# Four layers in two streams: release of second weights, place of the second half's norms, and emptying of rows

## The chip, the cores and the metric

The kernel runs on one core of a Trainium2 chip. The metric is device microseconds (us) of that core, from launch to end. TensorE multiplies matrices, VectorE and ScalarE work elementwise, GpSimd issues indirect DMAs here, and SyncE issues nearly all other DMAs. Each engine takes its instructions strictly in the order written for it and stands still when the next one's semaphore has not been reached.

## The reference

Eight batches of 512 tokens with 128 features pass through four residual blocks, each after a layernorm: a feed-forward layer with experts, an attention, and so on. The change lies in the first expert layer, which in the reference is

```
scores = xf @ gate_w + gate_b            # 24 experts
top_val, top_idx = lax.top_k(scores, 2)
prob = softmax(top_val)
h = gelu(xf @ w1e + b1e)                 # 128 -> 512, for each expert
y = h @ w2e + b2e                        # 512 -> 128
out += combine[:, e] * y
x = x + 0.5 * out
```

It is used twice with the same weights (rounds 0 and 1); a smaller layer with 8 experts of width 256 is used twice after it (rounds 2 and 3), with a linear attention in front of round 1 and a causal one in front of round 3. Only the two best experts of a token are computed by the kernel.

## The kernel before

The eight batches form two **streams** of four. In each round a stream's tokens are ranked by expert, their rows are scattered to a memory in DRAM that is grouped by expert in tiles of 128 rows, each tile is multiplied with its expert's weights, and the results are gathered back. In rounds 0 and 1 a stream's batches are ranked in two **halves** of two batches. While one stream's experts keep TensorE busy, the other stream does its norms, scores and attention.

The order of every engine's list is not written by hand: `Plan` is a small scheduler that runs when the program is built. Each step (an event `Ev(kind, stream, round, index)`) takes slots from pools (8 PSUM banks, 10 raw buffers, 7 buffers of second weights, 4 fetched groups, and so on), waits for marks of other steps, and is placed on its engines with costs from the table `work`. Where two steps are ready the rank decides. The engines' lists come out of that, and `paces` adds to GpSimd's list the TensorE steps that its DMAs have to let go first.

The steps at the start, with their lines in the profile:

- `w1_0`, `w1_1` (SyncE, L2164): the 24 first weights of the large layer and 4 pairs of the small one are loaded into raw buffers. The raw buffers are the memories `hid` (3) and `second` (7).
- `split_0`, `split_1`: TensorE cuts a row off each loaded part into a bank (L1229, L1230), ScalarE makes its high half-precision part (L1555), VectorE its low part (L1656). 28 parts in all.
- `norm_g` (VectorE, L1669 to L1704; the statistics of two batches are taken together), `turn_g` (TensorE transposes L1216, ScalarE copy L1483, rows to send L1489 and L1712), `score` (TensorE L1240, VectorE L1723).
- `r_top`, `r_rank`, `r_slot`, `r_page` (VectorE L1766 to L1859, one matmul group L1270): the two best experts of each token of a half and the slots of its rows. `r_slot` ends with L1835, which writes `slot_index`. `r_end`, `r_send` name each tile's expert (L1871 to L1882).
- `scatter` (GpSimd, L2096): 16 indirect DMAs for a half, 128 rows each. `zero` (SyncE, L2171) empties that memory beforehand.
- `fetch` (SyncE, L2207): 4 tiles back, transposed. `bring` (SyncE, L2194): one tile's second weights, 256 KB, into one of 7 buffers. `ystore` (L2219): results out.
- `l1` (TensorE L1399 to L1401, ScalarE L1571) and `l2` (L1418, L1421): first and second product of one tile, a **unit**; a stream has 56 units in round 0.
- `empties` (VectorE, L1639): rows 64 to 127 of several bias and selection tables are set to zero.

A `bring` that is the first user of its buffer waits in SyncE's program until VectorE has split all 28 parts:

```
if old:
    y.wait_ge(*expert_out[old.s].after(Ev("l2", *old[1:])))
else:
    y.wait_ge(*w1_low.after_all(w1_splits))
```

and in the plan all brings wait for the mark "split", set after the last part. The second half's norms of round 0 wait for the mark "placed", set when VectorE has finished `r_slot` of the first half.

Of the kernel before, what the change touches and what calls it, by code (L numbers as in the profile page):

```python
# [183 lines left out]
def copied(kib):  # L184

    return [(SY, 0.45, 0.0), (DMA, kib / 250, 2.0)]


def work(ev):
# [12 lines left out]
        "split_1": [[(PE, 1.2, 0.2), (SC, 0.7, 0.1), (VE, 0.8, 0.1)]],  # L202
        "zeros": [[(GP, 0.5, 0.1)]], "empties": [[(VE, 3.0, 0.1)]], "zero": ev.kind == "zero" and [copied(290 * len(zeroed_groups(ev)[1]))],
        "norm_a": [[(VE, 4.0, 0.1)]], "norm_g": [[(VE, 4.0 if ev.p else 1.15 if ev.i % 2 else 5.4, 0.1)]],
# [75 lines left out]
class Plan:  # L280
# [3 lines left out]
    def __init__(self):  # L284
# [6 lines left out]
        self.turned, self.second, self.hid, self.y = Pool(4), Pool(7), Pool(3), Pool(2)  # L291
        self.tensor = Pool(1)
        self.now, self.count, self.events, self.done, self.waiting, self.kept = 0.0, 0, [], set(), [], STREAMS
        for rank, steps in [((-1,), self.prepare())] + [((s,), self.stream(s)) for s in range(STREAMS)]:
# [150 lines left out]
    def prepare(self):  # L445
# [6 lines left out]
        def part(n):  # L452

            ev = W1_PARTS[n]
            yield Take(self.raw, [ev], 1)
            yield from self.stage(*ev)
            yield Await(["bias"])
            yield from self.stage("split" + ev.kind[2:], 0, 0, ev.i, {PE: lambda: self.give(self.raw, ev)})
            self.mark(("split", n))
# [23 lines left out]
        for b in range(SB):  # L483
            self.spawn(load("load_x", 1, b), rank)
        self.spawn(self.zeros(), rank)
        yield Await([("split", len(W1_PARTS) // 2)])
        self.spawn(load("load_select"), rank)
        yield Await([("split", n) for n in range(len(W1_PARTS))])
        self.mark("split")
        self.open_set(BIAS_SET)  # L490
# [55 lines left out]
    def gate(self, s, p, b):  # L546
# [11 lines left out]
        if layer is L1:  # L558
            self.spawn(shared(), (2 * p + s, 1, b))
        yield from self.stage("score", s, p, b, read)  # L560

    def combine(self, s, p, b):
# [56 lines left out]
    def part(self, s, p, q):  # L619

        if p == 0 and not first_part(p, q):
            yield Await([("placed", s, p, q - 1)])
        yield Join([self.batch(s, p, b) for b in of_part(p, q)])
        yield from self.ranked(self.places(s, p, q), (2 * p + s, 1 if p else 0, q))

    def places(self, s, p, q):
# [13 lines left out]
        def ranked():  # L640
            self.give(self.banks, (Ev("r_rank", s, p, q), 0))
            self.mark(("placed", s, p, q))
            if layer is L0:
                self.give(self.sets, user)
# [30 lines left out]
    def experts(self, s, p, team):  # L675
# [21 lines left out]
        def brings():  # L697
            yield Await(["split"])
            for unit in units:
                if unit % (LOAD_GROUPS * per_group) == units[0] % (LOAD_GROUPS * per_group):  # L700
                    yield from self.stage("regs", s, p, unit // per_group)
                ev = Ev("bring", s, p, unit)
                yield Take(self.second, [ev], layer.unit)
                self.spawn(bring(unit), rank)

# [149 lines left out]
def macaron_program(nc, x_in, w_in, bias_in, const_in, half_in, w1_0, w2_0, w1_1, w2_1, x_out):  # L855
    with ExitStack() as ctx:
# [345 lines left out]
        def tensor_program():  # L1202
# [180 lines left out]
            def layer1(ev):  # L1383
# [6 lines left out]
                t.wait_ge(*fetch_landed[plan.turned.at[rows]].after(rows))  # L1390
                t.wait_ge(*w1_low.after_all(w1_splits))
                t.wait_ge(select_loaded[layer], 16)
                bank_free(ev)
# [225 lines left out]
        def vector_program():  # L1619
# [16 lines left out]
            def empty_rows(ev):  # L1636

                for mem in (select_cut, w1_last, bias[:, :], first_select, selects_of(L0), selects_of(L1)):
                    m = v.do.memset(mem[BIAS_ROWS:P], 0.0)  # L1639
                m.then_inc(rows_empty.sem, 1)  # L1640
# [489 lines left out]
        def sync_program():  # L2130
# [52 lines left out]
            def bring_second(ev, expert):  # L2183
# [6 lines left out]
                else:  # L2190
                    y.wait_ge(*w1_low.after_all(w1_splits))
                for j in range(layer.unit):
# [154 lines left out]
```

## Time and profile before

| | us |
|---|---|
| median of 3 runs | 1080.23 |
| lowest and highest | 1077.62, 1081.27 |
| profiled execution, its own time | 1089.5 |
| its span, first to last instruction | 1088.2 |
| TensorE busy in the span | 919.6 |
| VectorE, ScalarE, GpSimd busy | 565.9, 486.3, 494.1 |

The profiled execution is one run with the recorder on, 9.3 us above the median of the runs without it; 1.3 us of it lie outside the span. Times below count from the start of the span. TensorE is the busiest engine with 85% of the span, but the share is low in the first slices (about 90 us) and at the end, where other engines and the loads set the pace. The granted clock of TensorE is shown beside its busy time: 1.00 is 2.4 GHz, 0.50 is 1.2 GHz.

### The profile page before, as it was taken

Reading aid. Unit: us, or ns where it says so; the run is one execution under the profiler, and the core shown is the slowest. Engines: PE = TensorE matmul, PEld = TensorE weight load, DVE = VectorE, ACT = ScalarE, POOL = GpSimd, SP = SyncE. Lnnn points to the kernel's source line nnn. Section 1 sums busy time; section 2 is a strip of 40 time slices with the busy share of each in tenths; the row PEclk is TensorE's granted clock in tenths of the full one; section 3 lists DMA queues with packets and bytes.
Section 4 is the critical chain, followed back from the end, with each engine's and each line's share of the span. In section 5 each row is a group of like instructions: output and inputs, shape, how many; then the busy total and the mean of one; then the engine's idle time right before and its main releaser. Section 6 shows DMA issues by size and latency. Waiting matters only on the chain.

```text
span 1088.2 us, 26668 instructions
## 1 busy us (share of the span) xinstructions
PE 919.6 (85%) x8696; PEld 799.1 (73%) x8696; DVE 565.9 (52%) x2218; ACT 486.3 (45%) x816; POOL 494.1 (45%) x519
## 2 busy tenths in 40 slices
PE   3768998998999489899899998996989989996680
PEld 2327897986888467788888898883867767885680
DVE  7787500064865165855047400688484897772022
ACT  3334442457645167635344544451525455662240
POOL 0451073271034770053372643677715654357666
PEclk9887998999999799999998999897999999998895
DMA  9666999985576684577894699945755545657993
GB/s 300 221 172 190 290 326 252 258 214 122 127 189 194 161 192 96 127 204 202 215 256 126 198 276 234 235 112 147 150 143 130 158 90 156 134 131 193 222 246 84
DMA packets 280223, 203.33 MB, mean 187 GB/s; under 512 B 146144, under 2 KB 233568, under 8 KB 279968
## 3 DMA queue, kind: packets, MB, share of 16 engines
q1 hardware_dynamic: 263712, 168.04, 61.0%
q0 software_dynamic: 16384, 33.59, 10.9%
q8 instruction: 81, 1.33, 0.5%
q14 instruction: 46, 0.38, 0.1%
HBM read 115.56 MB, written 58.72 MB: 160 GB/s over the span
## 4 chain that ended last, share of the span: by engine, by line
PE 51%; DVE 15%; DMA 11%; POOL 8%; issue 7%; ACT 5%; SPq 2%; POOLq 0%; DVEq 0%; ACTq 0%
PE bank L1421 17%; PE bank L1399 5%; POOL got L2116 4%; PE bank L1401 4%; PE bank L1400 4%; PE bank L1287 4%; POOL rows L2096 3%; DMA turned<-rows 3%; DMA got<-y_l,slot_index 3%; PE bank L1240 2%; PE bank L1259 2%; PE bank L1216 2%; PE bank L1418 2%; DMA rows<-rows_sent,slot_index 2%; PE bank L1249 1%
## 5 line engine op out<-in xcount | busy, mean ns | idle before, releaser
L2096 POOL DMA_INDIRECT rows<-rows_sent,slot_index x256 | 248.9, 972 | 371.4 <-issue 206.7
L1421 PE MATMUL bank<-second,hid 128*128 128x128 f32 x2560 | 372.5, 288 | 0.0
L2116 POOL DMA_INDIRECT got<-y_l,slot_index x256 | 244.2, 954 | 217.0 <-issue 67.2
L1421 PEld LDWEIGHTS bank<-second,hid 128*128 128x128 f32 x2560 | 327.1, 196 | 3.4 <-issue 1.7
L1571 ACT ACTIVATE hid<-bank 128x512 f32<-128x512 f32 x320 | 190.5, 598 | 308.4 <-PE bank L1401 291.8
L1399 PE MATMUL bank<-turned,blocks_l 128*128 128x128 f16 x1280 | 244.4, 225 | 57.2 <-DMA turned<-rows 43.8
L1915 DVE SCALAR_TENSOR_TENSOR x_res<-got,share,x_res 128x128 f32<-128x128 f32 x256 | 77.3, 348 | 336.1 <-DMA got<-y_l,slot_index 333.7
L1401 PE MATMUL bank<-turned,blocks_l 128*128 128x128 f16 x1280 | 244.5, 225 | 0.0
L1400 PE MATMUL bank<-turned,blocks_l 128*128 128x128 f16 x1280 | 243.6, 224 | 0.0
L1399 PEld LDWEIGHTS bank<-turned,blocks_l 128*128 x1280 | 128.7, 101 | 73.1 <-issue 69.9
L1400 PEld LDWEIGHTS bank<-turned,blocks_l 128*128 x1280 | 128.6, 100 | 7.5 <-issue 4.5
L1401 PEld LDWEIGHTS bank<-turned,blocks_l 128*128 x1280 | 128.2, 100 | 1.7
L1418 PE MATMUL bank<-bias,blocks_l 128*128 128x128 f16 x416 | 92.7, 223 | 16.4 <-ACT hid L1571 7.5
L1581 ACT ACTIVATE y<-bank 128x512 f32<-128x512 f32 x104 | 62.1, 597 | 80.1 <-PE bank L1421 79.6
L1216 PE MATMUL bank<-const,xn 128*128 128x128 f32 x168 | 28.8, 300 | 42.7 <-DVE xn L1704 41.5
L1418 PEld LDWEIGHTS bank<-bias,blocks_l 128*128 x416 | 41.9, 101 | 23.7 <-issue 21.3
L1216 PEld LDWEIGHTS bank<-const,xn 128*128 128x128 f32 x168 | 20.3, 152 | 48.9 <-DVE xn L1704 45.6
L1287 PE MATMUL bank<-xt,weights 128*128 128x512 f32 x104 | 52.6, 645 | 0.7 <-ACT xt L1483 0.7
L1483 ACT ACTIVATE xt<-bank 128x512 f32<-128x512 f32 x42 | 25.1, 597 | 52.7 <-PE bank L1216 52.4
L1704 DVE TENSOR_SCALAR xn<-x_res,norm 128x128 f32<-128x128 f32 x168 | 46.8, 352 | 1.5
L1669 DVE BATCH_NORM_STATS2 norm<-x_res 128x6 f32<-128x128 f32 x192 | 41.2, 278 | 2.0 <-DMA x_res<-in_x_dram 1.1
L1287 PEld LDWEIGHTS bank<-xt,weights 128*128 128x128 f32 x104 | 20.3, 210 | 20.6 <-issue 19.3
(205 smaller groups left out, 1201.1 us busy)
## 6 DMA issues: line engine op xcount, KB each, us to landing
second<-in_w_dram SPq DMA_DIRECT2D x243, 256.0 KB, 5.5
y_l<-y SPq DMA_DIRECT2D x104, 256.0 KB
second<-in_w_dram SPq DMA_DIRECT2D x192, 128.0 KB
rows<-rows_sent,slot_index POOLq DMA_INDIRECT x256
got<-y_l,slot_index POOLq DMA_INDIRECT x256
rows<-set SPq DMA_DIRECT2D x1, 3584.0 KB, 16.8
rows<-set SPq DMA_DIRECT2D x7, 512.0 KB, 5.3
rows<-set SPq DMA_DIRECT2D x2, 1536.0 KB, 10.8
```

The lines of the kernel that those rows point to most:

```text
L1216: m = t.do.transpose(bk[:, at], xn[:, at], ccol("ident"))
L1287: t.do.matmul(bank_of(ev, j)[:, :], wcol(mat), xt, start=True, stop=True).then_inc(attn_made[ev.s].sem, 1)
L1399: t.do.matmul(out, high[:, at], xh, start=True, stop=False)
L1400: t.do.matmul(out, high[:, at], xl, start=False, stop=False)
L1401: m = t.do.matmul(out, low[:, at], xh, start=False, stop=True)
L1418: t.do.matmul(out, select, bcol("b2_0" if layer is L0 else "b2_1"), start=True, stop=False)
L1421: m = t.do.matmul(out, hid[:, at], second[:, at], start=False, stop=(c == C - 1))
L1571: m = a.do.activation(hid, hb[:, :], ACT.Gelu, scale=1 / (X_SCALE * W_SCALE))
L1581: a.do.activation(y_mem[plan.y.at[ev]], ob[:, :], ACT.Copy).then_inc(y_copied[ev.s].sem, 1)
L1915: m = v.do.scalar_tensor_tensor(x[:, t, :], rows[:, col:col + D], S[:, k, t:t + 1], x[:, t, :], ALU.mult, ALU.add)
L2096: d = g.do.indirect_dma_start(rows_dram[s][team], at, rows[:, 2 * D * i:2 * D * i + 2 * D], None)
L2116: d = g.do.indirect_dma_start(got_mem[slot][:, col:col + D], None, y_dram[layer][s][layer.team(ev.i)], at)
```

## The change

Three things, all in the plan of the start and the waits that belong to them:

1. A `bring` that first uses a buffer waits for the last split that read this buffer as a raw buffer, on TensorE, and no longer for all splits on VectorE. In the plan the brings may begin when the last part has got its raw buffer (mark "loaded").
2. The second half of round 0 begins when the first half's scores are done on VectorE ("scored"), not after its `r_slot` ("placed").
3. `empties` is cut in two: the two selections inside `blocks` are emptied by a second step that is ranked behind the splits, and `l1` waits for it.

```diff
-        "zeros": [[(GP, 0.5, 0.1)]], "empties": [[(VE, 3.0, 0.1)]], ...
+        "zeros": [[(GP, 0.5, 0.1)]], "empties": [[(VE, 1.4, 0.1)]], ...
...
             yield Take(self.raw, [ev], 1)
+            self.last_raw[self.raw.at[ev]] = ev
+            self.mark(("taken", n))
+
+            def read():
+                self.give(self.raw, ev)
+                self.mark(("raw", ev))
+
             yield from self.stage(*ev)
             yield Await(["bias"])
-            yield from self.stage("split" + ev.kind[2:], 0, 0, ev.i, {PE: lambda: self.give(self.raw, ev)})
+            yield from self.stage("split" + ev.kind[2:], 0, 0, ev.i, {PE: read})
...
+        self.spawn(self.stage("empties", 0, 0, 1), (0, 2, len(W1_PARTS)))
         yield Await([("split", len(W1_PARTS) // 2)])
         self.spawn(load("load_select"), rank)
+        yield Await([("taken", len(W1_PARTS) - 1)])
+        self.mark("loaded")
         yield Await([("split", n) for n in range(len(W1_PARTS))])
-        self.mark("split")
...
         yield from self.stage("score", s, p, b, read)
+        self.mark(("scored", s, p, b))
...
         if p == 0 and not first_part(p, q):
-            yield Await([("placed", s, p, q - 1)])
+            yield Await([("scored", s, p, b) for b in of_part(p, q - 1)])
...
         def brings():
-            yield Await(["split"])
+            yield Await(["loaded"])
...
                 yield Take(self.second, [ev], layer.unit)
+                if self.second.before[ev] is None:
+                    yield Await([("raw", self.last_raw[self.hid.n + self.second.at[ev]])])
...
                 t.wait_ge(*w1_low.after_all(w1_splits))
+                t.wait_ge(*rows_empty.after(Ev("empties", 0, 0, 1)))
...
-                for mem in (select_cut, w1_last, bias[:, :], first_select, selects_of(L0), selects_of(L1)):
+                for mem in (selects_of(L0), selects_of(L1)) if ev.i else (select_cut, w1_last, bias[:, :], first_select):
...
                 else:
-                    y.wait_ge(*w1_low.after_all(w1_splits))
+                    y.wait_ge(*w1_part.after(split_of(plan.last_raw[plan.hid.n + slot])))
```

Lines of the changed kernel stand 13 or 14 below those of before from there on. The lists of the engines change only near the start; from the middle of the first stream's experts in round 0 on they are the same.

**VectorE, statistics of the first stream's second half.** Before, behind the first half's slots and the third split:

```order
L1834 TENSOR_REDUCE route_l<-set 128x8
L1835 CAST slot_index<-route_l 128x8
L1656 SCALAR_TENSOR_TENSOR blocks_l<-bank,blocks_l 128x512
L1669 BN_STATS norm<-x_res 128x6 x8
L1672 BN_AGGR norm<-norm 128x2 x8
```

Now, behind the first half's second pick:

```order
L1783 TENSOR_REDUCE route_l<-set 128x8
L1784 TENSOR_TENSOR set<-const,route_l 128x192
L1683 BN_STATS norm<-x_res 128x6 x8
L1686 BN_AGGR norm<-norm 128x2 x8
L1688 TENSOR_SCALAR norm<-norm 128x8
```

The norms have moved ahead of the ranking and of every split; the second half's `r_slot` has thereby moved from behind the 15th split to behind the 6th.

**TensorE, just ahead of the first expert.** In the first row the tile's expert is read, L1216 and L1240 (now L1229 and L1253) are transposes and scores of the second stream's first two batches. Before:

```order
L1373 TENSOR_LOAD tile_expert
L1216 MATMUL bank<-const,xn 128x128 x8
L1240 MATMUL bank<-const,xt 128x24 x8
L1399 ISA
L1399 MATMUL bank<-turned,blocks_l 128x128
```

Now:

```order
L1386 TENSOR_LOAD tile_expert
L1229 MATMUL bank<-const,xn 128x128 x4
L1253 MATMUL bank<-const,xt 128x24 x4
L1229 MATMUL bank<-const,xn 128x128 x4
L1253 MATMUL bank<-const,xt 128x24 x4
L1413 ISA
L1413 MATMUL bank<-turned,blocks_l 128x128
```

The two batches now go one after the other, where both transposes had stood ahead of both scores. The experts still come behind them.

**SyncE, the second stream's first fetch** (`rows1` is the second stream's memory, `rows0` the first's; in brackets the semaphores that are waited for). Before, behind the store of group 8 and ahead of the bring of unit 43:

```order
L2219 DMA y_l00_0<-y 128x4x128 [waits y_copied0]
L2207 DMA_TRANSPOSE turned<-rows1_0 128x2x512 [waits scattered1_0,scattered1_1,hidden_made0,scattered1_2,scattered1_3]
L2194 ISA [waits expert_out0]
L2194 DMA second<-in_w2_0_dram 128x512
L2207 DMA_TRANSPOSE turned<-rows0_0 128x2x512 [waits hidden_made0]
```

Now, behind the store of group 9 and the bring of unit 47:

```order
L2233 DMA y_l00_0<-y 128x4x128 [waits y_copied0]
L2192 TENSOR_LOAD tile_expert0
L2208 ISA [waits expert_out0]
L2208 DMA second<-in_w2_0_dram 128x512
L2221 DMA_TRANSPOSE turned<-rows1_0 128x2x512 [waits scattered1_0,scattered1_1,hidden_made0,scattered1_2,scattered1_3]
```

The fetch that waits for the second stream's scatters has moved behind five brings (units 43 to 47); the first stream's own fetches stand one group earlier than before.

## Rows read from the trace of the kernel before

**Rows 1.** The page, part 4: shares of the chain that ended last, by engine.

```profile
PE 51%; DVE 15%; DMA 11%; POOL 8%; issue 7%; ACT 5%; SPq 2%; POOLq 0%; DVEq 0%; ACTq 0%
```

**Rows 2.** Waits of VectorE from 25 to 77.1 us: total us, times, longest.

```profile
DVE scores L1723 <- PE bank L1240: 3.0, 2, 2.6
DVE tile_expert L1881 <- PE bank L1279: 1.6, 1, 1.6
DVE blocks_l L1656 <- ACT blocks_l L1555: 1.1, 1, 1.1
```

**Rows 3.** Timeline of VectorE: start, us, instructions, idle before in brackets.

```profile
3.63 1.88 DVE L1639 MEMSET blocks_l<- 64x1536 uint32 x2 [0.27 <-issue]
6.60 1.64 DVE L1669 BATCH_NORM_STATS2 norm<-x_res 128x6 f32<-128x128 f32 x8 [1.10 <-DMA x_res<-in_x_dram]
...
77.12 1.63 DVE L1669 BATCH_NORM_STATS2 norm<-x_res 128x6 f32<-128x128 f32 x8
```

**Rows 4.** Timeline of TensorE and ScalarE around the first expert, 82 to 92 us.

```profile
82.58 2.14 PE L1216 MATMUL bank<-const,xn 128*128 128x128 f32 x8 [7.70 <-DVE xn L1704]
84.51 3.47 PE L1240 MATMUL bank<-const,xt 128*128 128x24 f32 x16
91.07 0.28 PE L1399 MATMUL bank<-turned,blocks_l 128*128 128x128 f16 x1 [3.09 <-DMA turned<-rows]
...
83.73 0.60 ACT L1483 ACTIVATE xt<-bank 128x512 f32<-128x512 f32 x1 [8.15 <-PE bank L1216]
```

**Rows 5.** Timeline of GpSimd: first and last scatter of the first stream, and of the second.

```profile
33.84 1.13 POOL L2096 DMA_INDIRECT rows<-rows_sent,slot_index  x1 [32.28 <-issue]
...
84.68 0.96 POOL L2096 DMA_INDIRECT rows<-rows_sent,slot_index  x1 [0.31 <-issue]
135.24 0.96 POOL L2096 DMA_INDIRECT rows<-rows_sent,slot_index  x1 [49.60 <-PE bank L1401]
...
174.41 0.96 POOL L2096 DMA_INDIRECT rows<-rows_sent,slot_index  x1 [0.31 <-issue]
```

**Rows 6.** Windows of L2096 alone: stretch, length, busy us (count), clock, DMA share, GB/s.

```profile
33.00:59.00 26.00, 16.17 (x16) 0.80 0.63 207
...
135.00:176.00 41.00, 30.68 (x32) 1.00 1.04 306
```

**Rows 7.** Timeline of SyncE's queue: the first brings, and the fetch at 176 us.

```profile
77.40 3.49 SPq L2194 DMA_DIRECT2D second<-in_w_dram  x7
...
176.68 2.18 SPq L2207 DMA_TRANSPOSE turned<-rows  x1
179.05 0.43 SPq L2194 DMA_DIRECT2D second<-in_w_dram  x1
```

**Rows 8.** The tile `second`, 50 to 260 us: time from issue to landing.

```profile
DMA to landing us min/median/max: 4.4/5.5/5.9
```

**Rows 9.** Timeline of TensorE: second products of units 34, 35, 42, 43 and 45.

```profile
160.54 1.11 PE L1421 MATMUL bank<-second,hid 128*128 128x128 f32 x8
...
164.75 1.11 PE L1421 MATMUL bank<-second,hid 128*128 128x128 f32 x8
...
176.75 1.11 PE L1421 MATMUL bank<-second,hid 128*128 128x128 f32 x8
182.21 0.28 PE L1418 MATMUL bank<-bias,blocks_l 128*128 128x128 f16 x1 [3.69 <-DMA second<-in_w_dram]
182.29 2.02 PE L1421 MATMUL bank<-second,hid 128*128 128x128 f32 x8
...
188.34 1.11 PE L1421 MATMUL bank<-second,hid 128*128 128x128 f32 x8
```

**Rows 10.** Waits of TensorE from 85 to 300 us.

```profile
PE bank L1399 <- DVE tile_expert L1882: 1.2, 1, 1.2
```

**Rows 11.** Timeline of TensorE: two splits early, one later (L1229).

```profile
23.11 2.04 PE L1229 MATMUL bank<-hid,const 128*128 128x512 f32 x2 [3.79 <-issue]
...
59.31 1.02 PE L1229 MATMUL bank<-second,const 128*128 128x512 f32 x2
```

More of the change, by code:

```diff
@@ L202, in work @@
         "split_1": [[(PE, 1.2, 0.2), (SC, 0.7, 0.1), (VE, 0.8, 0.1)]],
-        "zeros": [[(GP, 0.5, 0.1)]], "empties": [[(VE, 3.0, 0.1)]], "zero": ev.kind == "zero" and [copied(290 * len(zeroed_groups(ev)[1]))],
+        "zeros": [[(GP, 0.5, 0.1)]], "empties": [[(VE, 1.4, 0.1)]], "zero": ev.kind == "zero" and [copied(290 * len(zeroed_groups(ev)[1]))],
         "norm_a": [[(VE, 4.0, 0.1)]], "norm_g": [[(VE, 4.0 if ev.p else 1.15 if ev.i % 2 else 5.4, 0.1)]],
@@ L292, in __init__ @@
         self.tensor = Pool(1)
+        self.last_raw = {}
         self.now, self.count, self.events, self.done, self.waiting, self.kept = 0.0, 0, [], set(), [], STREAMS
@@ L641, in ranked @@
             self.give(self.banks, (Ev("r_rank", s, p, q), 0))
-            self.mark(("placed", s, p, q))
             if layer is L0:
```

## The prediction

> **What bounds the kernel now.** I read the chain that ended last first: half of it is TensorE, and VectorE, DMA and GpSimd share another third [rows 1]. From the first expert on, TensorE is the engine to be late on, so the change, which touches only the start, is worth what it brings forward the first expert, plus or minus the stalls of TensorE that its new lists make or remove later. The engines' lists are the same from the middle of round 0 on, and each step there waits for another step, not for a clock time, so I take it that what is won by then is kept to the end.
>
> The first expert's first product starts at 91.07, after 3.09 us of waiting for the fetch [rows 4]. Two lines of work meet there. One is GpSimd: 32 scatters, 33.84 to 85.64, with a hole in the middle because the second half's slots were late, then landing and fetch, 5.4 us from the last scatter's end to the product [rows 4, 5]. The other is VectorE: it splits the 28 weight parts, then takes the second stream's statistics at 77.12 [rows 3], and TensorE turns and scores those batches from 82.58 to 87.98, in its list ahead of the experts [rows 4]. The scatters end last now, by 3.1 us.
>
> The second place is around 180 us. SyncE stands at the second stream's first fetch until its scatters have landed and passes it at 176.68. Behind it in the queue is the bring of unit 43, issued at 179.05 [rows 7]. TensorE waits 3.69 us for these weights and then runs at half clock for two units (2.02 instead of 1.11 us for the second product) [rows 9].
>
> **The change part by part.** First, the norms ahead of the ranking.
>
> GpSimd's line. The first half's slots now come behind the second half's statistics and its normalised rows, 5.5 us if they take what the second stream's do (77.12 to the turn at 82.58 [rows 3, 4]), less the two splits that stood ahead of them, 1.3 us. So the first scatter moves from 33.84 to about 38. The second half's slots stand behind 6 splits and not 15, and the norms are done, so they are ready about 54, before the first half's 16 scatters end; nothing else holds GpSimd. 32 scatters without a hole take 40.1 us (135.24 to 175.37 for the second stream's, end of the last one included [rows 5]): 38 + 40 = 78. With the same 5.4 us behind them the rows could be multiplied at 83.5, not 91.07.
>
> A row and a rule differ here. The 16 scatters that ran beside a busy VectorE took 16.17 us, and of the 32 that ran while it stood idle each took 0.96 us (30.68 by 32), so the first cost 1.01 each [rows 6]: 0.05 us dearer, 1.6 us for 32 at worst. The Trainium skill, "GPSIMD Engine Reference", section "8. Key points", says that GpSimd shares its SBUF interfaces with VectorE and that they contend when VectorE's instruction has two inputs in SBUF; the picks and slots are such instructions. By the row the scatters end at 78, by the rule read strictly some us later; this case's trace shows almost none of it, and I keep the row. The 1.6 us would still fit under the next line.
>
> VectorE's line. Between 25 and 77 it waits 5.7 us: 3.0 for scores that stand on TensorE behind splits, 1.6 for the naming of the tiles, 1.1 for a split at half clock [rows 2]. Now the scores run before TensorE goes on splitting, the naming is asked for many splits earlier, and the first split on VectorE comes after ScalarE has long made its high part. I let all three go. Added to the line is the second part of `empties`: 1.88 us of memsets, which cost nothing before, as VectorE then waited 1.10 us more for its first batch at 6.60 [rows 3]. They are now on the path behind the last large split. One pair of small splits goes behind the first norms (0.7 us). For what TensorE may hold up when VectorE runs through the last ten splits I add 0.9 us: 77.1 - 5.7 + 1.9 - 0.7 + 0.9 = 73.5 for the second stream's statistics. 5.4 us later TensorE can turn the first batch, at 78.9. It now goes batch by batch with ScalarE's copy in between: 1.1 (half of 2.14) + 0.7 (copy 0.60 and the passing on) + 1.8 (half of 3.47) is 3.6 us for one, 7.2 for both, where both together took 5.4 [rows 4]. So TensorE is free for the experts at 86.1. That is later than the fetch at 83.5: the limit passes from the scatters to VectorE's line, and the first product comes at 86.1, **5.0 us earlier**. Bounds: 7.5 us if TensorE is at full clock by then and the scores take half, 1 us by the third rival below.
>
> Second, the brings. They wait no longer for VectorE, so the seven first ones are out some us earlier. I cost this at **nothing**: before they were issued from 77.40 to 80.89 and land within 5.9 us [rows 7, 8], thus by 86.8, and the first second product comes after two or three first ones, near 89 now. If the old wait were kept, that cover would be about 2 us, so the new wait protects the gain rather than makes one.
>
> Third, SyncE's list. The fetch that waits for the second stream's scatters now stands behind the brings of units 43 to 47. Unit 43's bring can go when unit 36 is through, long before 176, and the stall goes. Its price: from unit 42 at 176.75 to unit 45 at 188.34 are 11.6 us for three units [rows 9]; undisturbed ones are 1.7 us apart (seven from 164.75 to 176.75 take 12.0), 5.1 for three. So 6.5 us, of which I take **6.2**, since something of it may stay. What is late next? SyncE gets to that fetch when unit 40 is through, about 174.5, and the scatters land at about 176: they are let go by one first product earlier in TensorE's list and take the same 40.1 us. SyncE then stands 1.5 us there, and the bring of unit 48 goes at about 178; its 5.5 us to land [rows 8] end at 183.7, while unit 48 would be due at 176.75 + 6 x 1.7 = 187. Three us to spare. The wait hides.
>
> Another 1.2 us TensorE waits for the second stream's tile names at its `regs` [rows 10]; one first product of 0.7 us now stands ahead of it: **0.7** (0 to 1.2).
>
> The large stall that I leave is the one before unit 35, 4.2 us from unit 34's second product to its own instead of 1.7 [rows 9]: that bring still stands behind a zeroing of the same size.
>
> Sum: 5.0 + 0 + 6.2 + 0.7 = 11.9 us. The profiled execution of 1089.5 would become 1077.6. The runs without a recorder have a median of 1080.23, and I take the same gain off it: **1068.3**.
>
> **The rivals.**
>
> *The stall at 180 comes back elsewhere.* SyncE's wait at the fetch has only been moved. If the scatters land 3 us later than I think, or transfers are slow there, unit 48 or 49 takes the place of unit 43. For it: the margin is 3 us and the landing times vary by 1.5 [rows 8]. Against it: five brings have passed by then. It leaves 5.7 us: 1074.5.
>
> *TensorE's clock falls between the splits.* In the new list TensorE waits for VectorE several times between 40 and 58 us, and a split costs 2.0 us and not 1.0 in its larger matmuls at the lower clock [rows 11]. If four of the splits that VectorE then follows closely are slow, its line ends 4 us later and the first product comes only 1 us earlier: 1072.3. The Trainium skill, "TensorE: Matmul & The Clock Gate", section "HAM oscillation — how this bites in real kernels", tells of a loop whose waits let the clock fall again and again. Rows 9 show such a fall after one wait of 3.69 us, none that shows it for waits of 1 or 2.
>
> *Slower: the loads set the pace.* Between 100 and 174 the DMA engines carry brings, fetches, results and the zeroing, and the bring of unit 35 is already late [rows 9]. If they can't give more, TensorE, being 5 us earlier, waits those 5 us there, and the clock falls with it; the price of such a fall is the 2.9 us that rows 9 hold beyond the wait itself (6.5 less 3.69). It decides from the point where the transfers land later than 7 units x 1.7 us after their issue. Then the first gain is returned and 2.9 are lost, and if with the late products the fetch's wait stalls again too, nothing else is won: 1083. Against it: before 144 no product waits for a bring, which land in 5.5 us [rows 8] of the 12 that the buffers give.
>
> *The change doesn't reach the path.* If VectorE keeps its waits and the scatters their holes, both terms of the start vanish and only SyncE's is left, if that: 1074 to 1080.
>
> **How the numbers follow.** My forecast, both gains: 0.64, 1064 to 1074. The moved stall: 0.14, 1074.5. The clock: 0.09, 1072. The loads: 0.07, 1083. No effect on the path: 0.06, half of it within 0.3%. About 0.3% (3.2 us) is what a measurement here can tell from no change, so faster means below 1077. Faster: 0.64 + 0.14 + 0.09 less some that falls short, 0.84. Same 0.09, slower 0.07. The range runs from 1062 (the start at its best, 7.5 us, unit 35's stall gone too, 2.5) to 1077.
>
> **What would show it.** In the profile of the changed kernel: the two halves' scatters run without a hole and end near 78; the second stream's statistics begin near 73 and the first product near 86, waiting on the scores of the second stream, not on the fetch; no wait on `second` near 175 and full clock there; SyncE standing 1 to 4 us at the fetch behind unit 47. I am wrong if the first product comes after 89, if a unit between 43 and 50 waits for its weights, or if the gain at 200 us is not found at the end.

## The result, and the profile of the changed kernel

| | before | after |
|---|---|---|
| median of 42 runs each, us | 1082.31 | 1076.79 |
| lowest and highest, us | 1074.26, 1091.67 | 1069.37, 1084.17 |
| ratio, with its 95% interval | | 0.995 [0.9933, 0.9968] |
| span of the profiled execution, us | 1088.2 | 1079.6 |

The change makes the kernel faster by 5.4 us (0.5% of 1082.31; 3.5 to 7.3 by the interval). That is the forecast direction, but less than half of the 11.9 us of the sum. Ratios here and below leave out the few runs in the slower of the chip's two states.

The start came out nearly as worked out. VectorE of the changed kernel, the memset that is now on its path and the second stream's statistics [rows 3]:

```profile
69.30 1.88 DVE L1653 MEMSET blocks_l<- 64x1536 uint32 x2 [0.38 <-issue]
...
73.21 1.63 DVE L1683 BATCH_NORM_STATS2 norm<-x_res 128x6 f32<-128x128 f32 x8
```

GpSimd, first and last scatter of the first stream, and the first of the second stream [rows 5]:

```profile
37.71 1.43 POOL L2110 DMA_INDIRECT rows<-rows_sent,slot_index  x1 [36.16 <-DVE rows_sent L1726]
...
77.67 1.02 POOL L2110 DMA_INDIRECT rows<-rows_sent,slot_index  x1 [0.30 <-issue]
129.07 0.96 POOL L2110 DMA_INDIRECT rows<-rows_sent,slot_index  x1 [50.38 <-DMA rows<-set]
```

TensorE around the first expert, where before it stood at the fetch until 91.07 [rows 4]:

```profile
78.77 1.11 PE L1229 MATMUL bank<-const,xn 128*128 128x128 f32 x4 [6.86 <-DVE xn L1718]
80.57 1.90 PE L1253 MATMUL bank<-const,xt 128*128 128x24 f32 x8 [0.69 <-ACT xt L1497]
82.30 1.09 PE L1229 MATMUL bank<-const,xn 128*128 128x128 f32 x4
84.08 1.90 PE L1253 MATMUL bank<-const,xt 128*128 128x24 f32 x8 [0.69 <-ACT xt L1497]
85.80 0.28 PE L1413 MATMUL bank<-turned,blocks_l 128*128 128x128 f16 x1
```

The 32 scatters have no hole and end at 78.69, the first product comes at 85.80 and waits for no fetch: 5.27 us earlier than before.

Then the gain was lost. The next table follows it by the start of each unit's second product (TensorE's timeline, L1421 before, L1435 after):

| unit | before | after | earlier by |
|---|---|---|---|
| 0 | 95.94 | 89.47 | 6.5 |
| 20 | 136.00 | 128.66 | 7.3 |
| 27 | 148.39 | 140.77 | 7.6 |
| 28 | 150.06 | 145.55 | 4.5 |
| 34 | 160.54 | 158.20 | 2.3 |
| 36 | 166.71 | 166.59 | 0.1 |
| 42 | 176.75 | 177.15 | -0.4 |
| 45 | 188.34 | 182.17 | 6.2 |
| 60 | 213.55 | 207.69 | 5.9 |

From unit 28 to 36 all of it goes, and by unit 42 the changed kernel is 0.4 us behind; from 42 to 45 another gain comes, the stall that SyncE's fetch had made [rows 9]. (Two of the expectations below give 175.5 and 172.1 as the starts of units 42 and 40 of the changed kernel; these are units 41 and 39, and the two start at 177.15 and 173.81.) TensorE's timeline shows the waits in the first of these stretches (unit 28, unit 30, unit 35):

```profile
145.49 0.23 PE L1432 MATMUL bank<-bias,blocks_l 128*128 128x128 f16 x1 [2.94 <-DMA second<-in_w_dram]
...
150.44 0.23 PE L1432 MATMUL bank<-bias,blocks_l 128*128 128x128 f16 x1 [0.49 <-DMA second<-in_w_dram]
...
163.75 0.23 PE L1432 MATMUL bank<-bias,blocks_l 128*128 128x128 f16 x1 [3.77 <-DMA second<-in_w_dram]
```

SyncE's queue says what stands ahead of these brings (L2208); L2185 are the zeroings, here the two of 1.5 MB, L2221 the fetches:

```profile
134.65 0.52 SPq L2185 DMA_DIRECT2D rows<-set  x1
135.34 1.96 SPq L2208 DMA_DIRECT2D second<-in_w_dram  x2
137.35 5.10 SPq L2221 DMA_TRANSPOSE turned<-rows  x1
...
151.49 1.24 SPq L2185 DMA_DIRECT2D rows<-set  x1
152.91 0.53 SPq L2208 DMA_DIRECT2D second<-in_w_dram  x1
153.48 5.52 SPq L2221 DMA_TRANSPOSE turned<-rows  x1
...
175.90 1.25 SPq L2221 DMA_TRANSPOSE turned<-rows  x1
```

And the chain that ended last runs through exactly these two brings (start, us to the landing):

```profile
135.34 9.90 DMA second<-in_w_dram
...
152.91 10.60 DMA second<-in_w_dram
```

A bring behind a zeroing of 1.5 MB takes 9.9 and 10.6 us to land, and a fetch behind it takes SyncE 5.1 and 5.5 us to issue, where those from 80 to 135 us take 1.2 to 3.1: all that is behind the fetch goes out late. (The 5.5 us of rows 8, with which the prediction reckoned, are not the brings' median: that line comes from the five raw parts loaded into `second` from 53.20 to 59.50, and it has no bring in it.) Before, the same two zeroings had also stood there, but TensorE was late itself and saw only the second of them, as 2.5 us before unit 35.

The windows of the changed kernel show how full the DMA engines are there, and where they are not (columns: length, busy us of PE, PEld, DVE, ACT, POOL with counts, granted clock, DMA share, GB/s):

```profile
85.00:90.00 5.00, 5.00 (x47) 5.00 (x47) 4.08 (x15) 2.42 (x4) 0.00 (x0) 0.58 0.01 3
...
120.00:140.00 20.00, 19.68 (x240) 19.25 (x241) 0.62 (x4) 9.86 (x16) 8.49 (x9) 1.00 1.11 324
140.00:160.00 20.00, 15.35 (x182) 14.16 (x181) 0.00 (x0) 5.97 (x10) 15.12 (x17) 1.00 1.11 318
160.00:180.00 20.00, 16.25 (x182) 16.10 (x183) 0.00 (x0) 6.59 (x12) 7.01 (x8) 0.91 1.15 297
```

The DMA share is above 1 for 60 us and the rate 297 to 324 GB/s. The Trainium skill, "DMA: Bandwidth & Descriptors", section "Specifications", names about 358 GB/s as what one core gets from HBM. The stretch is near that figure; by the bytes that the trace counts, single windows of 5 us go above it (376 at 135 to 140 us, 396 at 155 to 160).

### The profile page after: what moved, and what is told of

It reads as the page before. It is cut to its first block, busy times and chain, and to the rows that moved or that the text cites. A ratio compares the mean times of both kernels' runs of the same rounds, so it can differ in the third digit from the quotient of the medians.

```text
span 1079.6 us, 26666 instructions
## 1 busy us (share of the span) xinstructions
PE 917.0 (85%) x8696; PEld 796.1 (74%) x8696; DVE 566.2 (52%) x2218; ACT 486.2 (45%) x816; POOL 494.0 (46%) x519
## 4 chain that ended last, share of the span: by engine, by line
PE 49%; DVE 18%; DMA 12%; issue 7%; POOL 6%; ACT 5%; SPq 3%; POOLq 0%; DVEq 0%; ACTq 0%
PE bank L1435 16%; PE bank L1413 5%; DMA turned<-rows 4%; PE bank L1415 4%; PE bank L1414 4%; PE bank L1300 4%; POOL got L2130 3%; DMA got<-y_l,slot_index 3%; POOL rows L2110 3%; PE bank L1253 2%; DMA second<-in_w_dram 2%; PE bank L1272 2%; DVE xn L1718 2%; PE bank L1432 2%; DVE norm L1683 2%
## 5 line engine op out<-in xcount | busy, mean ns | idle before, releaser
L1435 PE MATMUL bank<-second,hid 128*128 128x128 f32 x2560 | 372.7, 288 | 0.0
L1435 PEld LDWEIGHTS bank<-second,hid 128*128 128x128 f32 x2560 | 327.3, 196 | 3.6 <-issue 1.7
L1229 PE MATMUL bank<-const,xn 128*128 128x128 f32 x168 | 28.9, 299 | 37.0 <-DVE xn L1718 35.4
L1229 PEld LDWEIGHTS bank<-const,xn 128*128 128x128 f32 x168 | 20.5, 153 | 42.5 <-DVE xn L1718 39.4
L1253 PE MATMUL bank<-const,xt 128*128 128x24 f32 (+1 forms) x232 | 32.8, 277 | 4.0 <-ACT xt L1497 4.0
```

The source lines that it names most:

```text
L1435: m = t.do.matmul(out, hid[:, at], second[:, at], start=False, stop=(c == C - 1))
```

## The experiments

The edits move steps in SyncE's list after the planner has made it (`plan.order[SY]`), or undo one part of the change. Of each kernel the tables give the start of some second products from its trace, and the ratio to the kernel before on the same chip; experiments 1 to 3 ran on one chip, 4 and the first run of 7 on a second, 5, 6 and the second run of 7 on a third. Each trace is one execution.

**1. Only the fetch of the second stream, moved in the kernel before.**

```diff
         plan = Plan()
+        steps = plan.order[SY]
+        steps.remove(Ev("fetch", 1, 0, 0))
+        steps.insert(steps.index(Ev("bring", 0, 0, 47)) + 1, Ev("fetch", 1, 0, 0))
```

> The kernel before with one step moved: SyncE's fetch of the second stream's first group stands behind the bring of unit 47 and no longer behind that of unit 42; nothing else differs. Theory (the gain of the change that is left is this move alone, and the earlier start is given back): the wait of 3.7 us before unit 43 and the half clock behind it go, 6.5 us, so a ratio of about 0.994 and no wait for weights near 180 us; the wait before unit 35 stays. Rival (the wait only moves on to unit 48, and what was won comes from the start): ratio 1.00 within 0.002, and a stall of 3 us or more near unit 48.

Measured: 0.9943 [0.9919, 0.9968]. This one line, with nothing of the start changed, gives what the whole change gives (0.995). No unit from 36 to 47 waits for weights any more. So the earlier start pays nothing in the changed kernel that these runs can tell. The stall before unit 35 stayed:

```profile
162.04 0.23 PE L1421 MATMUL bank<-bias,blocks_l 128*128 128x128 f16 x1 [2.57 <-DMA second<-in_w_dram]
```

**2. The two large zeroings out of that stretch, behind unit 55.** In the changed kernel, and in the kernel before together with the fetch:

```diff
+        for ev in (Ev("zero", 1, 0, 7), Ev("zero", 0, 0, 1)):
+            steps.remove(ev)
+            steps.insert(steps.index(Ev("bring", 0, 0, 55)) + 1, ev)
```

> The changed kernel with two steps moved in SyncE's list: the two zeroings of 1.5 MB stand behind the bring of unit 55, at the end of the first stream's experts, and no longer ahead of the brings of units 28 and 35. Theory (these two transfers, ahead of a bring that TensorE needs within 12 us, return the earlier start): no waits for weights at units 28 to 31 and 35, unit 42 some 7 to 8 us earlier than in the changed kernel (175.5), so 6 to 8 us less than it in all, ratio to the kernel before 0.986 to 0.990. Rival (the transfers between 100 and 165 us are too many whatever their order, the fetches, brings and the scatters would do it too): units 28 to 35 are late all the same and the ratio stays at 0.995.

> The kernel before with the fetch moved as in the run with that move alone and both zeroings of 1.5 MB moved behind the bring of unit 55; norms, emptying and the waits of the brings stay as before. Theory: the stall before unit 35 (2.5 us) and that before unit 43 (6.5 us) go, ratio about 0.992; the distance to the changed kernel with the same zeroings moved is the worth of the earlier start, 5 to 6 us. Rival (the earlier start is worth nothing even with the transfers out of the way): both have the same time within 2 us.

Measured: 0.9932 [0.9906, 0.9958] and 0.998 [0.9953, 1.0008]: less than the theory wanted in the changed kernel, and in the kernel before less than the fetch alone had brought (0.9943). The traces say why. In the changed kernel with this edit no unit up to 47 waited for its weights, and unit 47 stood at 173.02, 12.5 us ahead of the changed kernel without the edit (185.52). Then the zeroings came, at their new place. SyncE's queue there:

```profile
179.08 1.40 SPq L2189 DMA_DIRECT2D rows<-set  x2
180.52 8.44 SPq L2225 DMA_TRANSPOSE turned<-rows  x1
189.14 1.50 SPq L2212 DMA_DIRECT2D second<-in_w_dram  x3
```

and TensorE's wait at unit 56:

```profile
194.44 0.29 PE L1436 MATMUL bank<-bias,blocks_l 128*128 128x128 f16 x1 [5.33 <-DMA second<-in_w_dram]
```

The next fetch took 8.44 us to issue, the bring behind it was late, unit 56 came at 194.52, 8.5 us behind unit 55 (185.99). The kernel before has the same wait there (5.06 us). The stall had been moved, not removed: its cause was still to be proved by a place where the zeroings cost nothing.

**3. The third part undone.** All rows are emptied at the start again, as before, and the planner's cost of that step goes back from 1.4 to 3.0 us:

```diff
-        self.spawn(self.stage("empties", 0, 0, 1), (0, 2, len(W1_PARTS)))
...
-                t.wait_ge(*rows_empty.after(Ev("empties", 0, 0, 1)))
...
-                for mem in (selects_of(L0), selects_of(L1)) if ev.i else (select_cut, w1_last, bias[:, :], first_select):
+                for mem in (select_cut, w1_last, bias[:, :], first_select, selects_of(L0), selects_of(L1)):
```

> The changed kernel with its third part undone: all rows are emptied at the very start again. 1.9 us leave VectorE's line ahead of the second stream's statistics, and the planner puts those ahead of the small splits, so the first expert should come 2 to 4 us earlier. Theory (what the start gains is returned at the large transfers): the time stays within 2 us of the changed kernel's, ratio 0.994 to 0.997. Rival (the start counts in full): 2 to 4 us less than the changed kernel, ratio 0.991 to 0.993.

Measured: 0.9904 [0.9867, 0.9941]; median 1072.87. The theory's 0.994 to 0.997 missed; the rival's 0.991 to 0.993 is nearer. In the trace the first product came at 83.06 instead of 85.80: without the memset of 1.88 us, and with 24 splits ahead instead of 27, the second stream's statistics began at 68.04 instead of 73.21. But the planner's list moved too (the large zeroings behind the brings of units 29 and 36), and unit 37 still waited, while unit 60 came 7.4 us ahead of the changed kernel (200.27 against 207.69), three times what the start gained; so this run alone doesn't say what the third part costs.

**4. The two zeroings where the DMA engines were idle,** behind the first two fetches, in the changed kernel, in the kernel before (with the fetch moved as in 1), and in the kernel of 3:

```diff
+        for ev in (Ev("zero", 0, 0, 1), Ev("zero", 1, 0, 7)):
+            steps.remove(ev)
+            steps.insert(steps.index(Ev("fetch", 0, 0, 1)) + 1, ev)
```

> The changed kernel, with the two 1.5 MB zeroings that stood behind the brings of units 27 and 34 put behind the first two fetches, into the stretch of 85 to 90 us where the DMA engines of the changed kernel were idle (share 0.01, 3 GB/s). Theory: between 95 and 175 us the transfers set the pace, and these 3 MB (9.4 us at the 320 GB/s of that stretch) are what takes the earlier start back. Then no unit from 28 to 36 waits for weights, unit 36 comes near 156 instead of 166.6, and 5 to 8 us remain at the end: ratio 0.988 (0.985 to 0.991). Rival 1: the bytes only move the stall, as they did when they were put behind unit 55; then the fetches and brings right behind them are late, units 2 to 15 wait, and the ratio stays at 0.993 to 0.996. Rival 2: what is won by unit 60 is lost in the later rounds: units 28 to 60 earlier by 8 us, the ratio still 0.995.

> The kernel before, with the second stream's first fetch behind the bring of unit 47 and the two 1.5 MB zeroings behind the first two fetches: the same order of transfers as in the run above, but with the old start (first product some 5 us later). Theory: with the transfers out of the way the start counts, so this kernel ends 4 to 7 us later than the run above: ratio 0.993 to 0.995, hardly better than with the fetch moved alone (0.9943), since with the late start only the 2.6 us before unit 35 are to be won. Rival (the start is worth nothing whatever the transfers do): both runs within 2 us of each other.

> The changed kernel without its third part (all rows emptied at the start, as before) and with the two 1.5 MB zeroings behind the first two fetches: a candidate that should beat every kernel so far. Theory: the run without the third part started 2.5 us earlier than the changed kernel, had 0.9904, and still lost some 4 us at units 28 to 37 to the zeroings; without these 0.985 to 0.988. Rival: it is already at what the transfers allow, 0.990.

Measured: 0.9912 [0.988, 0.9944], 0.994 [0.9907, 0.9973] and 0.9885 [0.9833, 0.9937].

| start of unit | 0 | 27 | 36 | 47 | 52 | 60 |
|---|---|---|---|---|---|---|
| after | 89.47 | 140.77 | 166.59 | 185.52 | 193.88 | 207.69 |
| after, zeroings early | 87.83 | 138.74 | 153.79 | 172.19 | 185.02 | 198.53 |
| before, fetch moved | 92.86 | 145.56 | 163.99 | 182.38 | 191.24 | 205.37 |
| before, fetch moved, zeroings early | 93.92 | 146.61 | 161.69 | 180.09 | 189.32 | 202.84 |

With the zeroings in the middle, the early start is 4.8 us ahead at unit 27, but 2.6 us behind at unit 36 and 2.3 us behind at unit 60 (207.69 against 205.37). With the zeroings early, it is 7.9 us ahead at unit 36 and at unit 47, and 4.3 us at unit 60. So the start does count once the transfers are out of its way; that is the theory against rival 1 and against "the start is worth nothing". The whole times say so too. The first two kernels ran on the same chip, and the means of their runs are 4.1 us apart (0.7 to 7.5 by a 95% interval worked out from these runs). Experiment 2 has such a pair as well, on another chip: there the early start is worth 3.8 us (0.5 to 7.1). The first ratio, 0.9912, stands just outside the range that was expected. The third, 0.9885, lies between theory and rival; its trace has a wait of 2.89 us before unit 48. The DMA engines took the bytes at 85 to 100 us (share, GB/s at the row's end):

```profile
85.00:100.00 15.00, 14.30 (x162) 14.09 (x160) 13.88 (x58) 6.78 (x12) 0.00 (x0) 0.90 1.08 318
...
140.00:160.00 20.00, 20.00 (x255) 19.86 (x253) 0.00 (x0) 8.89 (x16) 15.22 (x16) 1.00 1.14 303
```

TensorE is busy all through 140 to 160, where the changed kernel had 15.35 of 20, at the same DMA share (1.14 against 1.11): a share above 1 alone is no stall. The 4.5 us that went between units 47 and 52 (12.83 instead of five times 1.67) are a new stall. TensorE at units 47 to 49:

```profile
172.19 1.11 PE L1439 MATMUL bank<-second,hid 128*128 128x128 f32 x8
176.65 0.29 PE L1436 MATMUL bank<-bias,blocks_l 128*128 128x128 f16 x1 [2.68 <-DMA second<-in_w_dram]
176.72 2.02 PE L1439 MATMUL bank<-second,hid 128*128 128x128 f32 x8
...
179.93 1.19 PE L1439 MATMUL bank<-second,hid 128*128 128x128 f32 x8
```

and SyncE ahead of it, which stood at the second stream's fetch until 171.21 with the bring of unit 48 behind it:

```profile
171.21 1.25 SPq L2225 DMA_TRANSPOSE turned<-rows  x1
172.65 2.44 SPq L2212 DMA_DIRECT2D second<-in_w_dram  x3
```

It is the rival of the prediction that moved the stall from unit 43 to unit 48, for 4.5 us of the 6.2 that the prediction had put for it.

**5. The fetch three brings later as well:** behind the bring of unit 50, on the changed kernel and on the kernel of 3, both with the zeroings early.

```diff
+        steps.remove(Ev("fetch", 1, 0, 0))
+        steps.insert(steps.index(Ev("bring", 0, 0, 50)) + 1, Ev("fetch", 1, 0, 0))
```

> The changed kernel with the two 1.5 MB zeroings behind the first two fetches (as in the run that had 0.9912) and, beside that, the second stream's first fetch behind the bring of unit 50 instead of 47. In that run no unit before 48 waited, unit 47 stood at 172.2, and then units 48 to 51 lost 4.5 us: SyncE stood 6.9 us at the fetch with the bring of unit 48 behind it. Theory: it is the fetch's wait again, the rival of my prediction, and three more brings ahead of it cover it: unit 52 at 180 to 181 instead of 185.0, ratio 0.987 (0.984 to 0.990). Rival: the scatters' landing sets the second stream's first product anyway (unit 56 at 191.7 in that run), so the 4.5 us come back there and the ratio stays at 0.991.

> The same two moves (zeroings behind the first two fetches, the second stream's first fetch behind the bring of unit 50) on the changed kernel without its third part: the candidate for the fastest kernel. With the zeroings alone moved it had 0.9885. Theory: another 3 to 4 us from the wait before unit 48: 0.985 (0.982 to 0.988). Rival as in the run before: 0.988.

Measured: 0.9847 [0.9806, 0.9887], median 1065.86; and 0.9867 [0.9817, 0.9916], median 1069.21. In the first of them unit 47 stands at 172.08 and unit 52 at 180.44, five times 1.67 later; unit 56 at 187.13, not 191.7; no unit of the stream waits for its weights. The two largest of TensorE's waits that are left from 85 to 300 us:

```profile
PE bank L1439 <- ACT hid L1592: 3.1, 2, 2.3
PE bank L1236 <- DVE xn L1725: 2.6, 2, 2.4
```

This kernel beats the kernel before and the changed one: its interval lies below that of the change (0.9933 to 0.9968). That the later fetch adds to the early zeroings is shown by the trace (unit 60 at 194.59 instead of 198.53), not by the ratios, whose intervals overlap (0.9847 and 0.9912). Undoing the third part on top brought no more that can be measured: 0.9 us at unit 60 (193.72 against 194.59), and overlapping intervals at the end. What the third part costs stays open for that reason.

**6. The amount or the lump?** The same two zeroings in the changed kernel, each in three pieces of 0.5 MB, spread over the same stretch:

```diff
+        for s in range(STREAMS):
+            ZERO_PARTS[s][-1:] = [(1, range(g, g + 2)) for g in range(0, L1.groups, 2)]
...
+        pieces = [Ev("zero", 1, 0, i) for i in (7, 8, 9)] + [Ev("zero", 0, 0, i) for i in (1, 2, 3)]
+        for ev, unit in zip(pieces, (23, 26, 29, 32, 35, 38)):
+            steps.insert(steps.index(Ev("bring", 0, 0, unit)) + 1, ev)
```

> The changed kernel with the two 1.5 MB zeroings each cut into three of 0.5 MB, which go behind the brings of units 23, 26, 29, 32, 35 and 38: the same bytes in the same stretch, but no lump. Theory 1 (the amount): between 100 and 175 us the DMA engines carry all they can, so the 3 MB cost their 9 us in whatever pieces; units 28 to 40 lose what the start won and the ratio is 0.994 to 0.997, as for the changed kernel. Theory 2 (the lump): a bring behind 1.5 MB lands 10 us after its issue instead of 5.5, behind 0.5 MB about 7, and the seven buffers cover 11.7 us; then no unit waits by more than 1 us, unit 40 comes near 161 instead of 172.1, and the ratio is 0.989 to 0.992.

Measured: 0.9927 [0.9896, 0.9958], which neither theory gives alone. The traces tell more: from unit 20 to unit 40 the changed kernel takes 45.2 us, the cut one 40.7, the one with the zeroings early 33.5. By these three executions the lump costs 4.5 us and the amount 7.2, as far as the pieces' other places in the queue don't matter. Smaller pieces gave back less than half of what another place for the bytes did. The Trainium skill, "Perfetto Trace Analysis", section "DMA Optimizations", says of splitting that it may let some pieces start sooner, where the DMA engines are generally idle; here they were not idle (a share above 1), and splitting gave back 4.5 of 11.7 us.

**7. The first and the second part undone.**

```diff
-        self.mark("loaded")
...
+        self.mark("split")
...
-            yield Await(["loaded"])
+            yield Await(["split"])
...
-                    y.wait_ge(*w1_part.after(split_of(plan.last_raw[plan.hid.n + slot])))
+                    y.wait_ge(*w1_low.after_all(w1_splits))
```

```diff
-            yield Await([("scored", s, p, b) for b in of_part(p, q - 1)])
+            yield Await([("placed", s, p, q - 1)])
...
+            self.mark(("placed", s, p, q))
```

> The changed kernel with its first part undone (the brings wait for all splits on VectorE again). The planner then puts the second stream's first fetch behind the bring of unit 37, not 47. Theory: the fetch waits for the scatters with the brings of unit 38 and later behind it, a stall of 5 to 6 us comes back at one of the units 38 to 44, and the earlier start is given back to the transfers as in the changed kernel: ratio 0.998 to 1.003. Rival (the earlier start is what the change's gain comes from): 0.993 to 0.996, as with all three parts.

> The changed kernel with its second part undone (the second half begins after the first half's slots, as before). The planner then puts the second stream's first fetch behind the bring of unit 40. Theory: the start gains little (first product 1 to 2 us earlier than in the kernel before), and the fetch with three brings fewer behind it than before still stalls a unit near 40 to 43: ratio 0.998 to 1.002. Rival (the brings' own wait is what pays): 0.995.

Measured: 0.9996 [0.9964, 1.0028] without the first part, 0.9935 [0.9906, 0.9964] without the second. The first ratio is as expected. In its trace the first second product came at 87.63, even earlier than after, and by unit 42 all of it was lost, at units 25 to 27, 33 to 35 and 38 to 40 (177.81 against 176.75 in the kernel before): the planner now put the two large zeroings behind the brings of units 24 and 32, and the fetch behind that of unit 37. So the start does not need the earlier brings. What the first part is worth through the place of SyncE's fetch alone is not shown, since the zeroings moved with it: at unit 60 the trace is only 0.3 us behind the changed kernel's (208.03 against 207.69), and the intervals of the ratios just overlap. The second missed: I expected a ratio of 0.998 to 1.002, and the kernel is no slower than with the second part; I expected the first product 1 to 2 us earlier than in the kernel before, and it came at 86.24, 4.8 us earlier than in that profile, though GpSimd's hole was back (7.53 us). TensorE's row says that the fetch is only 2.20 us late there:

```profile
86.24 0.28 PE L1414 MATMUL bank<-turned,blocks_l 128*128 128x128 f16 x1 [2.20 <-DMA turned<-rows]
```

The scatters end at 81.44 with the hole, in a list where the second half's slots come behind 13 splits and not 15, and TensorE's turn is at 78.62 as in the changed kernel. The second part's own worth at the start is thus half a microsecond, the sum of two effects of opposite sign. It ends the scatters 2.75 us earlier (78.69). But without it both transposes stand ahead of both scores again, so TensorE is through with them at 84.04, where the changed kernel, batch by batch, is through at 85.80. The trace has the stall at units 41 to 43 again, as expected, and a smaller one at units 33 to 35; at unit 60 it is 0.9 us ahead of the changed kernel (206.84 against 207.69).

## Why the prediction was wrong, by its own steps

**GpSimd's line: right.** First scatter 37.71 (predicted about 38), slots of the second half at 53.76 (54), end 78.69 (78). The row that I kept against the rule on GpSimd and VectorE held: beside a VectorE that was busy all the time, scatters cost 0.96 us like the others, from 40.72 to 76.41 with one of 1.29, and so they did while VectorE made the second half's slots (49.89 to 52.43). The contention that the Trainium skill's "GPSIMD Engine Reference", section "8. Key points", names did not show.

**VectorE's line and the first product: right.** Statistics 73.21 (73.5), turn 78.77 (78.9), first product 85.80 (86.1), 5.3 us won for the 5.0 of the sum. The limit did pass from the fetch to VectorE. The memset of 1.88 us was on the path as said. Two cautions. Of the waits that I let go altogether, 1.4 us are left (0.8 for splits, 0.6 for the naming), where I had put 0.9, so that the sum fits to 0.3 us is in part luck. And the four executions with the old start that I have, of 95.94, 92.86, 94.67 and 93.92 us to the first second product, differ by 3 us, and the profiled one of before is the latest. Part of the 6.5 us of the first table is that; the five with the start of the changed kernel stand at 87.59 to 89.47.

**The brings at no cost: right.** With the old wait (experiment 7) the first second product came at 87.63 and no later.

**The tile names, 0.7 us: right.** The wait of 1.16 us at 126.09 [rows 10] is gone in the changed kernel.

**SyncE's fetch, 6.2 us: right, and nearly all that was left.** From unit 42 to 45 the changed kernel takes 5.02 us instead of 11.59. The move alone gives 0.9943. Only the detail missed: SyncE did not stand 1.5 us at that fetch, since the units had become late by then; it passed at 175.90, 6.8 us after the last scatter's end (169.14).

**The step that failed: "what is won by then is kept to the end", with its companion, that the one large stall I leave is the one before unit 35.** I took the lists as chained only through steps. But from unit 28 to 36 TensorE's pace was set by the brings, which landed late behind 3 MB of zeroing in a stretch with a DMA share above 1; with these bytes elsewhere (experiments 2 and 4) the waits are gone and the early start counts. The 7.6 us of unit 27 became 0.1 at unit 36: a new wait of 2.94 us before unit 28, and that before unit 35 grew from 2.5 us to 3.9 (5.6 between the two products less 1.7), at the lower clock behind it (0.91 in the window of 160 to 180). The term of 5.0 us came to nothing.

**The rival that came.** "The loads set the pace" said just this: the first gain is returned at the loads, with the clock's fall on top. I gave it 0.07, on the ground that no product before 144 waited for a bring and that brings land in 5.5 us of the 12 that seven buffers give. That ground was misread: the five landings of rows 8 are of raw parts at 53 to 60 us, none of a bring. The chain of the kernel before that ended last shows two brings with their landings from 145 to 185 us; the first is that of unit 35, behind the zeroing (start, us to the landing):

```profile
154.04 10.41 DMA second<-in_w_dram
...
179.05 2.92 DMA second<-in_w_dram
```

The brings behind the large zeroings are the ones that mattered, and I had named the zeroing ahead of unit 35 myself without asking what it does to an earlier TensorE. The rival's price of 2.9 us beyond the first gain (6.5 less 3.69 is 2.8) is near what two single traces show, 2.6 us behind experiment 1 at unit 36; the ratios can't tell it. Its second half did not come: the fetch did not stall, and 1083 became 1076.8. The moved stall at unit 48 (0.14) came as soon as the transfers were out of the way, in experiment 4. The clock's fall between the splits (0.09) did not come: from 42 us on the larger splits took TensorE 1.02 to 1.12 us, beside waits of up to 1.58.

**The last sentence of the prediction** named three signs of being wrong, and none of them came: 85.80 is before 89, no unit from 43 to 50 waited, and what was won at 200 us (unit 56 at 200.57 instead of 206.74) was there at the end. They could not tell, since the 5.0 us went between 145 and 167 us and the gain at 200 was the fetch's alone. From unit 60 on, what is won is mostly kept: 5.9 us earlier than before at unit 60 gives 5.4 by the ratio (0.995), 15.0 gives 9.5 (0.9912), 19.0 gives 16.6 (0.9847); the widest gap is that of the kernel without the first part, with 5.5 and 0.4 (0.9996). In part that is the late start of the profiled execution of before, and in part what single executions differ by. Single spans do not carry that far: the two kernels of experiment 5 reach unit 96 at 307.87 and 309.00 and end at 1059.2 and 1071.7.

## What to carry to other kernels

Before a gain is carried to the end, look at the DMA share of every stretch behind it: where it is at 1 and a few buffers ahead are all the slack, an earlier start can be given back, and the large transfer in that stretch is what should be moved, to where the share is low. Judge a transfer by the landing of those that stand behind the large ones, not by a median, and see first which transfers the median is of. And a queue's wait that is moved behind more work must be checked again once something else has become faster, as the fetch did at unit 48.

## What the runs showed of the hardware

- Issuing is not free: a transposing fetch that takes SyncE 1.24 us at other times took 5.1 and 5.5 us behind one zeroing of 1.5 MB and 8.44 behind two, and SyncE issued nothing else in that time. Others in the same stretch, with no zeroing right ahead, took up to 4.1 us.
- Cutting the same 3 MB into six pieces returned only 4.5 of the 11.7 us that they cost in a full stretch.
- The same wait did not always cost the same: behind 2.57 us of idle time (experiment 1) and 2.94 us (unit 28 of the changed kernel) the second product ran in 1.11 us, the first of them at a granted clock of 1.00 from 160 to 165 us; behind 2.68 us (experiment 4) it took 2.02, at a clock of 0.67 from 175 to 180.
